# All 32 attention chunks written out with constants, and the expert stage's routing as a pipeline of groups

**Profile.** The page is one execution under the profiler, slowest core; times in us unless marked ns, Lnnn a source line. Parts: engine busy times, 40 slices in busy tenths (PEclk is TensorE's granted clock), DMA queues, the critical chain, the costliest instruction groups (busy, mean ns, idle before and its releaser), DMA issues. The chain is left out here.

```text
span 4354.4 us, 244012 instructions
## 1 busy us (share of the span) xinstructions
PE 3622.1 (83%) x106896; PEld 2669.4 (61%) x106896; DVE 3655.9 (84%) x6386; ACT 3311.3 (76%) x3946; POOL 2066.1 (47%) x1846
## 2 busy tenths in 40 slices
PE   7648888888888888888888888888988877099997
PEld 4316666666666666666666666666666656067775
DVE  5489999999899999998999999999999824188985
ACT  2019999999899999998999999999999981044442
POOL 0014445454444445454544544555555531556665
PEclk9759999999999999999999999999999997599998
DMA  5312222222222222222222222222222226345554
GB/s 106 76 56 72 68 72 69 71 73 71 64 69 67 70 70 69 69 73 65 70 69 67 74 71 71 73 74 72 73 73 71 72 58 235 123 134 150 148 147 114
DMA packets 366999, 368.52 MB, mean 85 GB/s; under 512 B 108420, under 2 KB 342788, under 8 KB 361892
## 3 DMA queue, kind: packets, MB, share of 16 engines
q1 hardware_dynamic: 346564, 331.19, 28.1%
q0 software_dynamic: 16320, 20.52, 2.5%
q10 hardware_dynamic: 3040, 0.98, 0.1%
HBM read 95.74 MB, written 51.28 MB: 34 GB/s over the span
## 5 line engine op out<-in xcount | busy, mean ns | idle before, releaser
L737 DVE TENSOR_REDUCE mxp<-b_mx 128x1 f32<-128x512 f32 x4064 | 2622.1, 683 | 237.6 <-PE b_mx L856 201.7
L711 ACT ACTIVATE b_pr<-b_sc 128x1024 f32<-128x1024 f32 x2048 | 1980.2, 1019 | 298.1 <-PE b_sc L837 281.7
L879 PE MATMUL b_acc<-b_pr,vp 128*32 128x128 f32 x32768 | 1153.5, 276 | 31.8 <-issue 28.2
L879 PEld LDWEIGHTS b_acc<-b_pr,vp 128*32 128x32 f32 x32768 | 849.5, 109 | 296.3 <-issue 288.1
L825 PE MATMUL b_sc<-b_cm,b_rst 64*128 64x64 f16 x32768 | 806.2, 191 | 254.4 <-ACT b_pr L711 153.2
L825 PEld LDWEIGHTS b_sc<-b_cm,b_rst 64*128 64x128 f16 x32768 | 668.6, 95 | 468.2 <-ACT b_pr L711 247.7
L856 PE MATMUL b_mx<-kst,b_qt 64*128 64x512 f16 x4064 | 805.4, 390 | 145.2 <-DVE mxp L737 121.0
L634 POOL TENSOR_TENSOR b_ex<-b_ex 128x512 f32<-128x512 f32 x512 | 659.2, 1287 | 548.1 <-ACT b_ex L689 541.1
L644 POOL CAST b_rhi<-b_ex 128x512 f16<-128x512 f32 x512 | 315.8, 617 | 1078.1 <-ACT b_ex L698 771.1
L837 PE MATMUL b_sc<-b_qt,kst 64*128 64x64 f16 x32768 | 692.9, 191 | 71.0 <-issue 67.2
L837 PEld LDWEIGHTS b_sc<-b_qt,kst 64*128 64x128 f16 x32768 | 572.3, 95 | 94.5 <-issue 92.1
(11 more groups left out here) (151 smaller groups left out, 1793.4 us busy)
## 6 DMA issues: line engine op xcount, KB each, us to landing
b_rst<-b_rhi SPq DMA_DIRECT2D x1024, 128.0 KB
b_rst<-b_rlo SPq DMA_DIRECT2D x512, 128.0 KB
c_w1r<-in_L_ffn_W_dram SPq DMA_DIRECT2D x23, 1024.0 KB, 4.9
c_w2r<-in_L_ffn_W_dram SPq DMA_DIRECT2D x23, 1024.0 KB, 5.2
expert_tokens<-c_fill SPq DMA_DIRECT2D x23, 516.0 KB, 8.8
c_xb<-expert_tokens SPq DMA_DIRECT2D x23, 516.0 KB, 5.4
b_qt<-q_parts SPq DMA_DIRECT2D x64, 128.0 KB
attention_out<-b_att SPq DMA_DIRECT2D x34, 128.0 KB, 2.1
```

The source lines that it names most:

```text
L711: nc.scalar.activation(pr[:, jt % 2, half, :], sc[:, half].rearrange("p a b -> p (a b)"), ACT.Exp).then_inc(s["p_ready"], 1)
L737: nc.vector.tensor_reduce(mxp[:, head, part:part + 1], mx[:, (bank + ab) % MX_RING, :], AX.X, ALU.max).then_inc(s["mx_used"], 1)
L879: ins = pe.matmul(acc[32 * (h % 4):32 * (h % 4) + 32, h // 4, :], vp[:, jt, VW * h:VW * h + 32], pr[:, jt % 2, h % 2].rearrange("p (a h i) ...
```

**Timings so far.**

| | us |
|---|---|
| median of 3 runs | 4356.71 (4351.53 to 4359.45) |
| the profiled execution, its time | 4356.25 |
| its span in the profile | 4354.4 |
| PE busy | 3622.1 (83%) |
| DVE busy | 3655.9 (84%) |
| ACT busy | 3311.3 (76%) |
| POOL busy | 2066.1 (47%) |
| attention, last chunk's accumulators read at | 3586.2 |
| expert blocks, first of them starts at about | 3803 |

**Task.**

```python
x = x + attn(layernorm(x), ...)          # 1 x 4096 x 256
x = x + ffn(layernorm(x), ...)

# attn
scores = einsum('bihd,bjhd->bhij', q, k) / scale
logits = li[:, :, None, :] + lj[:, None, :, :] + rel_b            # 3 relations
bias = einsum('bijk,hk->bhij', softmax(logits, -1), logical_bias)
weights = softmax(scores + gate * bias, -1)
out = einsum('bhij,bjhd->bihd', weights, v) @ Wo.T + bo

# ffn
w, sel = top_k(xs @ Wg, 2);  w = softmax(w, axis=1)
h = relu(xs @ W1[e] + b1[e]);  out_e = h @ W2[e] + b2[e]          # each expert e
out = sum_k w[:, k] * out_e[sel[:, k]]
```

**Modification.** All 32 chunks of attention are written out with constants and the loop is gone. expert_tokens becomes larger: each expert has room for all 4096 tokens, 8 x 8 + 8 blocks of 512 rows, so that a token's place is its expert's base plus its rank and needs no totals. This tensor is cleared during attention, by one DMA after each of the 8 units of each chunk (256 DMAs, each 72 partitions x 2 rows of 1032 bytes); the 23 fills of the expert stage are gone. The expert stage up to the scatter runs in 8 groups of 4 tiles, in 10 steps, in which TensorE, ScalarE, VectorE and GpSimd work at different groups; each group's rows are scattered when its places are known, the second choice from a copy of the rows (b_rows, made by ScalarE). A table (blk_r) says which room each block reads. A row carries its token and the difference of its logits; its weight is made in the block stage as 1 / (1 + exp(difference)), with the exponential on ScalarE. ScalarE multiplies the results by the weight, where VectorE did, and each of a block's four adding DMAs waits for its own part of the results.

```diff
-PAD = NT // 2
+EB = S // TB
+DX = D + 2
+ZR = 2
+NOBODY = 1.0e6
+LOGIT_MAX = 87.0
+ROOMS = E * EB + EB
+ZP = ROOMS * TB // (NT * 8 * ZR)
 GT = 4
-DX = D + 2
 GROUPS = NT // GT
+BR = 3
...
 def in_chunks(eng, chunk):
 
-    with eng.Fori(0, LOOPS) as turn:
-        for n in range(UNROLL):
-            chunk(turn * UNROLL + n, n % 2, turn * (UNROLL // 2) + n // 2 + 1, False, n % QR)
-    for c in range(LOOPS * UNROLL, NT):
+    for c in range(NT):
         chunk(c, c % 2, c // 2 + 1, c == NT - 1, c % QR)
...
+        def sp_blank(sp, c, u):
+            sp.dma_start(xs_dram.rearrange("(n u p t) d -> n u p t d", n=NT, u=UNITS, t=ZR)[bass.ds(c, 1), u].rearrange("o p t d -> (o p) t d"),
+                         blank[0:ZP].unsqueeze(1).broadcast_to([ZP, ZR, DX])).then_inc(s["zero_out"], 16)
...
                     if u == 1:
                         sp_att(sp, c)
+                    sp_blank(sp, c, u)
...
             sp.dma_start(xb[:, b % 2].rearrange("p t d -> p (t d)"),
-                         xs_dram[b * TB:b * TB + TB].rearrange("(p t) d -> p (t d)", t=BT)).then_inc(s[f"x_in{b % 2}"], 16)
+                         xs_dram.rearrange("(n p t) d -> n p (t d)", p=P, t=BT)[bass.ds(room(sp, b), 1)].rearrange("o p x -> (o p) x")
+                         ).then_inc(s[f"x_in{b % 2}"], 16)
...
-            sp.wait_ge(s["fill_made"], 2)
-            for b in range(NBLK):
-                sp.dma_start(xs_dram[b * TB:b * TB + TB].rearrange("(p t) d -> p (t d)", t=BT),
-                             fill[:, :, :].rearrange("p t d -> p (t d)")).then_inc(s["zero_out"], 16)
-            sp.wait_ge(s["dve_job"], before("dve", start["XT"]))
-            sp.dma_start(sum_dram[0:S].rearrange("(t p) d -> p t d", p=P), x1[:, :, :]).then_inc(s["added"], 16)
-            sp.dma_start(sum_dram[S:S + TB].rearrange("(p t) d -> p t d", t=BT), fill[:, :, 0:D]).then_inc(s["added"], 16)
-            sp.wait_ge(s["blk_made"], 1)
+            for q in range(4):
+                t = slice(8 * q, 8 * q + 8)
+                sp.wait_ge(s["x1_added"], 4 * q + 4)
+                sp.dma_start(sum_dram[0:S].rearrange("(t p) d -> p t d", p=P)[:, t, :], x1[:, t, :]).then_inc(s["sums_in"], 16)
+            sp.dma_start(sum_dram[S:S + TB].rearrange("(p t) d -> p t d", t=BT), x1[:, 0:BT, :]).then_inc(s["sums_in"], 16)
+            sp.wait_ge(s["blk_made"], 2)
             fetch_first(sp, 0)
             fetch_second(sp, 0)
-            sp.wait_ge(s["xs_out"], 16 * TOP * NT)
+            for k in range(BR):
+                sp.wait_ge(s[f"xs_out{k}"], 16 * TOP * GT * ((GROUPS + BR - 1 - k) // BR))
...
-            pool.wait_ge(s["y_done"], BT * (b + 1))
             pool.wait_ge(s["row_kept"], 2 * (b + 1))
             for t in range(BT):
+                pool.wait_ge(s["y_done"], BT * b + t + 1)
                 nc.gpsimd.indirect_dma_start(
                     out=sum_dram, out_offset=bass.IndirectOffsetOnAxis(ap=row_token[:, b % 4, t:t + 1], axis=0),
                     in_=y[:, b % 2, t, :], in_offset=None, compute_op=ALU.add).then_inc(s[f"y_out{b % 2}"], 16)
...
-            pool.wait_ge(s["pos_made"], 1)
-            pool.wait_ge(s["xn_done"], NT)
-            pool.wait_ge(s["zero_out"], 16 * NBLK)
-            pool.wait_ge(s["token_made"], 1)
-            for r in range(TOP):
-                pool.wait_ge(s["w_made"], r + 1)
-                for t in range(NT):
+            for t in range(NT):
+                if t % GT == 0:
+                    pool.wait_ge(s["xn_done"], t + GT)
+                    pool.wait_ge(s["pos_made"], t // GT + 1)
+                    pool.wait_ge(s["diff_made"], 2 * (t // GT + 1))
+                    pool.wait_ge(s["rows_twice"], t // GT + 1)
+                for r in range(TOP):
                     nc.gpsimd.indirect_dma_start(
                         out=xs_dram, out_offset=bass.IndirectOffsetOnAxis(ap=pos[:, r, t:t + 1], axis=0),
-                        in_=a_rows[:, t, :], in_offset=None).then_inc(s["xs_out"], 16)
-            pool.wait_ge(s["added"], 32)
+                        in_=b_rows[:, t % (BR * GT), :] if r else a_rows[:, t, :], in_offset=None).then_inc(s[f"xs_out{t // GT % BR}"], 16)
+            pool.wait_ge(s["sums_in"], 16 * 5)
...
+        def add_projection(dve, g):
+            dve.wait_ge(s["bias_added"], g + 1)
+            for j in range(2):
+                t = GT * g + 2 * j
+                dve.wait_ge(s["projected"], 2 * g + j + 1)
+                nc.vector.tensor_tensor(x1[:, t:t + 2, :], x1[:, t:t + 2, :], ps[:, 2 + j, :].rearrange("p (t d) -> p t d", t=2),
+                                        ALU.add).then_inc(s["x1_added"], 1)
+        def variances(dve, g, links):
+            tiles = range(GT * g, GT * g + GT)
+            for j in range(2):
+                dve.wait_ge(s["x1_added"], 2 * g + j + 1)
+                for t in tiles[2 * j:2 * j + 2]:
+                    links(nc.vector.bn_stats(stats[:, t], x1[:, t]), t == tiles[-1])
+            for t in tiles:
+                links(nc.vector.bn_aggr(mv[:, t], stats[:, t]), t == tiles[-1])
+            nc.vector.tensor_scalar(rstd[:, GT * g:GT * g + GT], mv[:, GT * g:GT * g + GT, 1], EPS, None,
+                                    ALU.add).then_inc(s["var_done"], 1)
+        def normalise(dve, g, links):
+            dve.wait_ge(s["std_done"], g + 1)
+            links(nc.vector.reciprocal(rstd[:, GT * g:GT * g + GT], std[:, GT * g:GT * g + GT]), True)
+            for t in range(GT * g, GT * g + GT):
+                nc.vector.tensor_scalar(a[:, t], x1[:, t], mv[:, t, 0:1], rstd[:, t:t + 1], ALU.subtract,
+                                        ALU.mult).then_inc(s["xn_done"], 1)
...
+        def choose(dve, g, links):
+            tiles = slice(GT * g, GT * g + GT)
+            dve.wait_ge(s["gated"], g + 1)
+            nc.vector.tensor_copy(lg[:, tiles, :], ps[:, 6, 0:GT * E].rearrange("p (t e) -> p t e", e=E)).then_inc(s["lg_read"], 1)
+            dve.wait_ge(s["lg_read"], g + 1)
+            for t in range(GT * g, GT * g + GT):
                 nc.vector.max(out=top[:, t], in_=lg[:, t]).then_inc(s["top_done"], 1)
+            dve.wait_ge(s["top_done"], 2 * GT * g + GT)
+            for t in range(GT * g, GT * g + GT):
                 nc.vector.max_index(topi[:, t], top[:, t], lg[:, t]).then_inc(s["top_done"], 1)
+            nc.vector.tensor_tensor(a_rows[:, tiles, D + 1], top[:, tiles, 1], top[:, tiles, 0], ALU.subtract).then_inc(s["diff_made"], 1)
+            if g >= BR:
+                dve.wait_ge(s[f"xs_out{g % BR}"], 16 * TOP * GT * (g // BR))
+            twice = slice(GT * (g % BR), GT * (g % BR) + GT)
+            nc.vector.tensor_tensor(b_rows[:, twice, D + 1], top[:, tiles, 0], top[:, tiles, 1], ALU.subtract).then_inc(s["diff_made"], 1)
+            dve.wait_ge(s["top_done"], 2 * GT * g + 2 * GT)
+            links(nc.vector.tensor_copy(topf[:, tiles, :], topi[:, tiles, 0:TOP]), True)
+            experts_b = iota_f[:, 0:E].unsqueeze(1).broadcast_to([P, GT, E])
             for r in range(TOP):
+                links(nc.vector.tensor_tensor(chosen[:, r, tiles], experts_b, topf[:, tiles, r:r + 1].broadcast_to([P, GT, E]),
+                                              ALU.is_equal), r == TOP - 1)
+            links(nc.vector.tensor_tensor(mask[:, tiles, :], chosen[:, 0, tiles], chosen[:, 1, tiles], ALU.add), True)
+            if g == 0:
+                dve.wait_ge(s["ones_made"], 2)
+            nc.vector.tensor_reduce(here[:, :], mask[:, tiles, :].rearrange("p t e -> p e t"), AX.X, ALU.add).then_inc(s["mask_made"], 1)
+            dve.wait_ge(s["mask_made"], 2 * g + 1)
+            nc.vector.tensor_tensor(seen[:, g + 1], seen[:, g], here[:, :], ALU.add).then_inc(s["mask_made"], 1)
+            dve.wait_ge(s["mask_made"], 2 * g + 2)
+        def place(dve, g, links):
+            tiles = slice(GT * g, GT * g + GT)
+            dve.wait_ge(s["ranked"], g + 1)
+            nc.vector.tensor_tensor(slot[:, tiles, :], ps[:, 7, 0:GT * E].rearrange("p (t e) -> p t e", e=E),
+                                    base[:, :].unsqueeze(1).broadcast_to([P, GT, E]), ALU.add).then_inc(s["rank_read"], 1)
+            dve.wait_ge(s["rank_read"], g + 1)
             for r in range(TOP):
+                links(nc.vector.tensor_tensor(slot_r[:, r, tiles], chosen[:, r, tiles], slot[:, tiles, :], ALU.mult), r == TOP - 1)
             for r in range(TOP):
+                links(nc.vector.tensor_reduce(pos_f[:, r, tiles], slot_r[:, r, tiles], AX.X, ALU.add), r == TOP - 1)
+            nc.vector.tensor_copy(pos[:, :, tiles], pos_f[:, :, tiles]).then_inc(s["pos_made"], 1)
+        def blocks(dve, links):
+            dve.wait_ge(s["totals_done"], 1)
...
+            nc.vector.tensor_copy(blk_r[:, :], blk_i[:, :]).then_inc(s["blk_made"], 1)
         def keep_rows(dve, b):
             dve.wait_ge(s[f"x_in{b % 2}"], 16 * (b // 2) + 16)
```

(190 more changed lines are left out.)

167 lines of the change are left out of this document (40 added, 127 removed).

**Outcome.** Run time went down by 3.5%.

The changed kernel takes 4196.64 us (median of 4 runs, 4193.54 to 4208.01) against 4354.12 us for the kernel before beside it (4349.84 to 4359.45). The ratio is 0.9645, with a 95% interval of 0.9625 to 0.9664: 157.5 us less. The profiled execution took 4193.54 us, its span is 4191.8 us.

A forecast was written before the change was run, and what follows sets the result against it. It took attention's chunks and the serial stretch behind them as carrying the change, with TensorE pacing the blocks. Terms -110 (loop), +10 (clearing), -45 (groups) and -5 (tail) sum to -150, so 4207 us, between 4160 and 4270, faster with 0.95.

The forecast's parts named there:

- The loop's removal: Attention: 24 looped chunks, 103.8 us each, become written out at 4.6 to 4.8 us less each, about 110 us gained.
- the price of a written-out chunk: Attention: 98.3 us read from 8 intervals, put at 99 us because the last two have fewer maxima to take.
- The clearing DMAs: Attention: 256 DMAs on SyncE's queue, one more transfer to each six, delay relation rows; charged 10 us in all.
- The pipeline of groups: Between attention and blocks: scatters of seven groups hide behind other engines' work; blocks start near 3756 instead of 3803, 45 us gained.
- A step: Grouped expert stage: serial circle of normalise, turn, project, add, statistics, choose; estimated 14 us a step.
- the two short steps: Grouped expert stage: they follow the eight full steps, which start from 3619 us; all ten end at about 3740.
- the last scatters: End of grouped expert stage: one group's scatters, 10 us, stay unhidden; with them the blocks start near 3756 us.
- Weighing on ScalarE: Block stage: TensorE sets the pace there, so moving the weights to ScalarE gives nothing.
- Earlier adding DMAs: Tail after the blocks: of its 32 us, adding DMAs that start earlier save about 5 us.
- The strongest case against: Attention: clearing writes hold up relation rows 0.75 us in each of 256 units, 192 us not 10, ending at 4389; no chance given.

**Why the prediction was right in sum, and where its terms were off.**

The forecast was 4207 us against 4354 measured beside it, and the kernel takes 4196.6 us. The main cause of the gain is that TensorE no longer takes its wait values from registers. Writing out the 24 looped chunks in the kernel before, and nothing else, took it from 4355.65 to 4224.14 us, a ratio of 0.9699 (0.9677 to 0.972). With the changed kernel's loop put back on TensorE alone it took 4350 us in place of 4197, as with all five engines in the loop (4347). And with TensorE's register operations put back in straight code, without loop or jump, the changed kernel took 4331 us: 136 of the 158 us that TensorE's loop costs attention are there without the loop.

That the sum came out near is in part luck. By the traces, the loop's removal gave 24 us more than forecast and the groups 6.5 us more, while the clearing took 9 us more, the blocks 4 us and the tail 5 us; these misses cancel to 13 us of span.

- **The loop's removal, forecast -110 us, measured -134 us in the traces (-131.5 us in time).** The way was right: compare looped chunks with chunks of the same kernel that are already written out. The step that was mis-sized is the price of a written-out chunk. It was rounded up to 99 us, from 98.3 read, on the ground that the last of them have fewer maxima to take. A written-out chunk measures 98.1 us in the early part too: of the intervals at the end, only the very last is short (95.4 us). Two small things were left out as well: the first chunk ends 4 us earlier, and the last eight take 4 us less together.
- **What in the loop costs.** The forecast did not say, and took the 103.8 us as they stood. Jumping back is a small part: with six turns in place of three the kernel took 14.3 us more, about 5 us a jump, and the branch itself takes 3.7 to 4.9 us on TensorE in the traces. With TensorE's register operations kept and loop and jumps gone, the chunks were still 104.6 us apart. In that kernel TensorE stood for 143 us of 2200 with nothing to wait for, against 44.6 us with constants, and its halts of over 0.3 us stand multiples of 256 instructions apart (218 of 218 distances), also amid a group of matmuls. Within groups there are 199 of them with register operations, at more than one in three of such places, and 56 with constants, at one in ten. What makes a halt at such a place, and why register operations make more of them, no run shows. There are about 160 of these operations in a chunk, of 32 ns each, 5 us together. The loss is 5.7 us a chunk (104.6 against 98.9). The halts within groups, where no register operation stands, alone take 4.0 us more a chunk than with constants; how the rest is made up the runs don't tell.
- **The clearing DMAs, forecast +10 us, measured +19.0 us.** The forecast looked at TensorE's waits for the relation rows, 3.4 us in 400, and scaled a share of that. Between 500 and 2700 us those waits are 12.4 us without the clearing and 15.7 with it, 3.3 us more; TensorE's waits for nothing shown are 39.8 and 44.6 us, 4.8 us more. Its waits for VectorE's row maxima are the largest part, 7.3 us more (31.3 to 38.6), and those for ScalarE are 4.8 us less. So waits that the forecast did not look at carry more of the 17 us of that stretch than the relation rows do; why VectorE comes later is open. With TensorE in the loop the same DMAs cost 41.7 us in one trace each, about 39 by the medians of time. So the two costs don't simply add; why the clearing takes more beside TensorE's loop, no run shows.
- **The pipeline of groups, forecast -45 us, measured -51.5 us.** The forecast had the first blocks start at 3756 in place of 3803, which is 47 us. That it came near is luck: three of its parts were off. It started the first group at 3619 us, behind a load of 11.8 us that it took for the first one. That load is the fourth of four, and the kernel before projects only behind it; a first group needs the first load alone. TensorE starts 13.6 us after attention's last copy in place of 32.5, so 19 us were gained that the forecast did not have. A step was put at 14 us and measures 13.65 from the third on, 113.7 us for all eight, against 112. But the two short steps behind them, with the ranking, take 15.3 us where 9 were allowed (to 3613.6), and the last scatters, their landing and the first block's read take 22.8 us where 16 were allowed (3613.6 to 3636.33).
- **Weighing on ScalarE, forecast 0, measured +4.0 us.** The step that failed is "TensorE sets the pace, so weights on ScalarE give nothing". Two opposite changes hide in the 4 us. VectorE, free of the weighing, no longer holds up TensorE by 0.22 us a block (read from the traces; no run moved the weighing alone). But an engine with almost half its time free (ScalarE is busy for 211 us of 400) can still stand in the way at one place: a weighing of 0.50 us ran just ahead of ScalarE's reading of the next block's rows, for which the next block's first matmuls wait, 0.39 us a block. The period went from 22.13 to 22.31 us over 21 blocks, 3.8 us. With the reading put first it was 21.91 us and the stage 8 us shorter, so with the right order the weights on ScalarE do give something: 0.22 us a block against the kernel before.
- **Earlier adding DMAs, forecast -5 us, measured 0.** From TensorE's end to the end of the span it was 27.5 us and is 27.6. The forecast took the wait for all four parts of the results as what held the DMAs back. GpSimd itself did: it makes its last split of weights only after a wait of 10 us for ScalarE's part of them (10.1 before, 10.6 now), three blocks' adding DMAs follow that split, each block about 9.8 us with the wait for the block before to land, 29.5 us in all before (4306.0 to 4335.5) and 29.2 us now (4143.2 to 4172.5).

The strongest case against, that clearing writes hold up each of attention's 256 units by 0.75 us, did not come: 19.0 us over 256 DMAs are 0.07 us each.

**What to carry to other kernels.**

If a hardware loop holds long runs of short matmuls, look at TensorE first: compare its idle time with nothing waited for, in looped and in straight code (here 130.8 us of 2200 in the kernel before, 39.8 with its loop written out), and write out at least TensorE's part with constants. Whether the other engines can keep their loop beside it was not run here. The best estimate of what a written-out loop will take is a written-out stretch of the same work in the same trace, as it reads, with no correction that isn't itself read off. When work is cut into groups, ask for each load which part of it the first group needs. And when an engine with free time takes over an operation, put it behind whatever the bottleneck waits for on that engine, and ask in the tail which queue issues the last DMAs before counting on earlier data.

**What was not expected of the hardware.**

- Register operations of 32 ns on TensorE, about 160 in a chunk, cost 5.7 us in a chunk of 99 us (104.6 us from copy to copy in straight code with them, 98.9 with constants). Beside a TensorE in the loop, the same kinds of operations on the other four engines cost nothing that shows (last copy at 3629.0 us with the loop on TensorE alone, 3627.9 us with it on all).
- A jump back takes TensorE's sequencer 3.7 to 4.9 us, a branch that leaves the loop 0.08 us, and VectorE's branches 0.06 us.
- TensorE's halts of over 0.3 us with nothing to wait for stand multiples of 256 instructions apart (all 218 distances between neighbours with registers, all 63 with constants, from 500 to 2700 us): within matmul groups, 56 in 2200 us with constants and 199 with registers.
- The same 38 MB of clearing (256 DMAs of 145.1 KB), issued on SyncE's queue, cost 19.0 us beside straight code and about 40 us beside TensorE's loop.
